# Layer 3/4 attention outputs turned in 32x32 blocks by VectorE, layer 3 input copies on VectorE, elements entering one by one

**Profiler page.** One profiled execution on the slowest core, in us unless ns is written; L12 is line 12 of the kernel. 1 busy time (PEld: TensorE's weight loads), 2 busy tenths in 40 slices (PEclk: granted clock), 3 DMA queues, 4 the chain that ended last, 5 costly groups with the idle time before them and its releaser, 6 DMA issues.

```text
span 535.0 us, 15270 instructions; the slowest of 8 cores (531.0 to 535.0 us)
## 1 busy us (share of the span) xinstructions
PE 500.4 (94%) x6280; PEld 419.7 (78%) x6280; DVE 324.4 (61%) x1066; ACT 300.6 (56%) x882; POOL 167.7 (31%) x330
## 2 busy tenths in 40 slices
PE   4978988999999999999999998999999999999974
PEld 3866776898697899888877777897988779988653
DVE  0665777999424334455887878784772622534875
ACT  1524555477767433568746664575757835347671
POOL 3322312678734001010004421774727401000001
PEclk9989999999999999999999999999999999999998
DMA  8996000010000000010001000000000000000000
GB/s 205 335 333 224 2 2 3 11 26 17 7 1 15 12 1 21 21 32 26 7 18 32 8 11 2 2 2 1 1 4 2 1 1 0 2 3 1 11 1 31
DMA packets 9990, 19.23 MB, mean 36 GB/s; under 512 B 960, under 2 KB 8768, under 8 KB 9024
## 3 DMA queue, kind: packets, MB, share of 16 engines
q1 hardware_dynamic: 9920, 18.25, 10.9%
HBM read 17.20 MB, written 1.05 MB: 34 GB/s over the span
## 4 chain that ended last, share of the span: by engine, by line
PE 62%; DVE 5%; ACT 4%; POOL 2%; issue 1%; ACTq 0%; DVEq 0%; POOLq 0%
PE gen_ps L525 39%; PE gen_ps L517 7%; PE scores_ps L643 3%; PE gen_ps L697 3%; PE scores_ps L621 3%; PE gen_ps L709 3%; PE scores_ps L617 2%; ACT wide L856 1%; POOL prob L1039 1%; ACT probT L831 1%; DVE probT L1150 1%; PE scores_ps L679 1%; ACT probT L834 1%; POOL wide L1025 1%; ACT wide L807 1%
## 5 line engine op out<-in xcount | busy, mean ns | idle before, releaser
L525 PE MATMUL gen_ps<-actT,w_sb 128*128 128x128 f32 x1344 | 171.8, 281 | 10.1 <-DMA w_sb<-weights_dram 7.5
L525 PEld LDWEIGHTS gen_ps<-actT,w_sb 128*128 128x128 f32 x1344 | 160.9, 194 | 18.0 <-issue 8.5
L957 POOL TENSOR_TENSOR rstd<-ve,consts 128x1 f32<-128x1 f32 x56 | 32.3, 579 | 174.1 <-DVE ve L1114 143.9
L1154 DVE TENSOR_REDUCE words<-scores_ps 128x4 f32<-128x512 f32 x96 | 60.5, 682 | 17.3 <-PE scores_ps L621 17.1
L831 ACT ACTIVATE probT<-scores_ps 128x512 f32<-128x512 f32 x96 | 50.8, 609 | 30.8 <-PE scores_ps L679 30.8
L525 PE MATMUL gen_ps<-w_sb,actT 128*128 128x256 f32 x224 | 59.2, 390 | 0.8 <-ACT actT L894 0.7
L525 PE MATMUL gen_ps<-w_sb,wide 128*128 128x256 f32 x256 | 58.1, 380 | 0.4 <-ACT wide L807 0.4
L1039 POOL TENSOR_SCALAR prob<-prob,rden 128x128 f32<-128x128 f32 x128 | 45.6, 376 | 34.7 <-DVE rden L1212 34.3
L525 PEld LDWEIGHTS gen_ps<-w_sb,wide 128*128 128x128 f32 x256 | 47.8, 190 | 6.6 <-ACT wide L807 0.5
L807 ACT ACTIVATE wide<-gen_ps 128x512 f32<-128x512 f32 x48 | 28.7, 597 | 39.5 <-PE gen_ps L697 29.1
L838 ACT ACTIVATE prob<-prob,negmax 128x128 f32<-128x128 f32 x128 | 49.5, 394 | 2.1 <-DVE negmax L1142 2.1
(11 more groups left out here) (122 smaller groups left out, 791.9 us busy)
## 6 DMA issues: line engine op xcount, KB each, us to landing
w_sb<-weights_dram SPq DMA_DIRECT2D x2, 2048.0 KB, 30.3
w_sb<-weights_dram SPq DMA_DIRECT2D x2, 1024.0 KB, 32.8
w_sb<-weights_dram SPq DMA_DIRECT2D x1, 1536.0 KB, 19.9
rows_sb<-rows_dram SPq DMA_DIRECT2D x1, 1408.0 KB, 16.6
w_sb<-weights_dram SPq DMA_DIRECT2D x1, 1280.0 KB, 13.0
out_dram<-res SPq DMA_DIRECT2D x8, 128.0 KB, 1.8
w_sb<-weights_dram SPq DMA_DIRECT2D x3, 256.0 KB, 5.4
actT<-xT_dram SPq DMA_DIRECT2D x5, 128.0 KB, 2.1
```

The lines of the kernel that those rows point to most:

```text
L525: last = nc.tensor.matmul(ps, lhsT(c), rhs(c), start=(c == 0), stop=(c == chunks - 1))
L957: nc.gpsimd.tensor_tensor(dst, src, const("expo")[:, 0:width], ALU.pow)\
L1154: ins = nc.vector.tensor_reduce(top[:, u, :], ps, AX.X, ALU.max, negate=True)
```

**Old kernel.**

- time, three runs: 538.92 us median (537.91 to 538.98)
- the profiled execution: 536.83 us; slowest core's span 535.0 us (cores 531.0 to 535.0)
- TensorE matmul busy: 500.4 us, 94% of the span
- VectorE busy: 324.4 us, 61%
- ScalarE busy: 300.6 us, 56%
- GpSimd busy: 167.7 us, 31%
- granted TensorE clock, mean of a core: 0.989 to 0.998
- chain that ended last: TensorE 62%, VectorE 5%, ScalarE 4%, GpSimd 2%

**Computes.**

```python
x = L0(x, ctx)   # layers 0 and 1 of the kernel: causal self attention, then cross attention,
                 # 16 heads of 16, each with a residual and a layer norm; then a 256-256 MLP and a norm
x = L1(x, ctx, mask)   # layer 2: RMS norm, 16 query heads of 64 on 4 key heads, RoPE; then a gated MLP (1024)

def L2(query, context, ...):                       # layer 3
    q = layer_norm(query, gq, betaq); c = layer_norm(context, gkv, betakv)
    Q, K, V = q @ Wq + bq, c @ Wk + bk, c @ Wv + bv            # 16 heads of 16
    attn = softmax(Q @ K.T / 4)
    return query + (attn @ V) @ Wo + bo

def L3(query, key_in, mask, ...):                  # layer 4
    q, k, v = query @ Wq + bq, key_in @ Wk + bk, key_in @ Wv + bv
    scores = clip(0.5 * scores * mask + 0.5 * scores, -50, 50)
    out = softmax(scores) @ v @ Wo + bo
    return layernorm(query + out) * gamma + beta
```

**Modification.** In layers 3 and 4 VectorE turns the head outputs out of PSUM in 32x32 blocks (step "blocks"), divides by the sums, and turns the quotient again in 32x32 blocks straight into the operand of the product with Wo. "values" writes its columns in another order for these layers, and the rows of Wo and bv are permuted on the host to fit. The bias bv is no longer added to each element: once, TensorE multiplies it by Wo ("bo") and VectorE adds it to the rows bo3 and bo4. The four copies of layer 3's inputs out of PSUM go from ScalarE to VectorE. The steps of all engines stand in a new order, in which the second to fourth element of a group trail the first by more steps, and later elements enter one at a time; the loads of the weights are as before. The core of the diff:

```diff
+        flipped = wide[:, :, FF // 2:FF]
...
+        vb_wide = wide[:, G - 1, 3 * 512:4 * 512].rearrange("p (a c m) -> p a c m", a=2, c=C)
...
+            def output_biases(b):
+
+                pe.wait_ge(sem("vb_wide"), 4)
+                ready("o3")
+                ready("o4")
+                ps = begin("bo", b)
+                for a in range(2):
+                    last = product(ps[:, a * D:(a + 1) * D], lambda c: vb_wide[:, a, c, :],
+                                   lambda c: W(f"o{3 + a}")[:, c, :], C)
+                end(last, "bo", b)
...
+                pairs = ps.rearrange("p (c r e q) -> p c e r q", c=C, r=R, e=PAIR)
                 for u in range(U):
+                    cols = ps[:, u * S:(u + 1) * S] if a < 2 else pairs[:, u // PAIR, u % PAIR, :, :]
                     for k in range(HU):
-                        last = nc.tensor.matmul(ps[32 * k:32 * k + 32, u * S:(u + 1) * S],
-                                                v16[:, b % G, HU * u + k, :], probT[:, slot, u, k, :],
-                                                start=True, stop=True)
+                        last = nc.tensor.matmul(cols[32 * k:32 * k + 32], v16[:, b % G, HU * u + k, :],
+                                                probT[:, slot, u, k, :], start=True, stop=True)
...
                 elif name == "o":
-                    read_out(pe, f"zT{a}", b)
+                    pe.wait_ge(sem(f"turned{a}"), b + 1)
...
-                elif name == "tr" and a == 3:
-                    once(act, sem("su_vecs"), 16)
-                    ps = take(act, "tr3", b)
...
-                            ins = nc.scalar.activation(actT[:, g, at, :], ps[:, at * P:(at + 1) * P], ACT.Identity,
-                                                       bias=col(beta, c), scale=col(gain, c))
...
+            def by_blocks(a, b):
+
+                g = b % G
+                read_out(dve, f"v{a}", b)
+                read_out(dve, f"m{a}", b)
+                cells = flipped[:, g, :].rearrange("p (x w) -> p x w", w=VW)
+                link(nc.vector.reciprocal(rden[:, g, :], cells[:, :, 16]))
+                link(nc.vector.tensor_tensor(zn[:, g, :].rearrange("p (x d) -> p x d", d=16), cells[:, :, 0:16],
+                                             rden[:, g, :].unsqueeze(2).to_broadcast([P, H, 16]), ALU.mult))
+                nc.vector.transpose(actT[:, g, 0:2, :].rearrange("p c s -> p (c s)"), zn[:, g, :])\
+                    .then_inc(sem(f"turned{a}"), 1)
...
+                elif name == "blocks":
+                    ps = take(dve, f"v{a}", b)
+                    release(nc.vector.transpose(flipped[:, g, :], ps), f"v{a}", b)
+                elif name == "attended" and a > 2:
+                    by_blocks(a, b)
...
+                elif name == "tr":
+                    once(dve, sem("su_vecs"), 16)
+                    ps = take(dve, "tr3", b)
...
+                            ins = nc.vector.tensor_scalar(actT[:, g, at, :], ps[:, at * P:(at + 1) * P], col(gain, c),
+                                                          col(beta, c), ALU.mult, ALU.add)
```

More of the change, by code:

```diff
@@ L273 @@
 BANKS = (
-    "0101212112020100012010010211221211211212033030200203223023221323212310312101302102103032023032232301"
-    "0310132321312323123222313102121021203030202323232010102100121033030313013013033012310100101320101230"
-    "2032232230120101020213003303301012233232112121313312310130130301131010330310132032031123121301201102"
-    "120012001010313123210120201321223231213010101323232321010221323323121312312213123132"
+    "0101221012200022220200202202121112121203003022031311313103022313232332103123101203230303202030323202"
+    "3131131213031201310131023223323023200313202313102120111010210123232002302101230301003010131313131013"
+    "3130131302313233113123030131303010030101302313312021023020122112010203320303010301202120120020212013"
+    "03003103012101030121203031020022023202023303030300030"
 )
@@ L727, in tensor_program @@
                     shift(a, b)
+                elif name == "bo":
+                    output_biases(b)
                 elif name == "out2":
@@ L898, in scalar_program @@
                     with_gain("tr2", b, 2, "rms1")
-                elif name == "tr" and a == 3:
-                    once(act, sem("su_vecs"), 16)
-                    ps = take(act, "tr3", b)
-                    for k, (gain, beta) in enumerate((("gq", "betaq"), ("gkv", "betakv"))):
-                        for c in range(C):
-                            at = C * k + c
-                            ins = nc.scalar.activation(actT[:, g, at, :], ps[:, at * P:(at + 1) * P], ACT.Identity,
-                                                       bias=col(beta, c), scale=col(gain, c))
-                    release(ins, "tr3", b)
                 elif name == "x2T":
@@ L1043, in gpsimd_program @@
                     rsqrt(ve[:, g, 0:1], rstd[:, g, 0:1], "ve_4", "rstd_4", b)
-                    once(pool, sem("su_rows"), 16)
+                    once(pool, sem("bo_ready"), 2)
                     nc.gpsimd.tensor_tensor(res[:, g, :], xs[:, g, :], row("bo3"), ALU.add)\
@@ L1209, in vector_program @@
                     scores_out(a, b, u)
+                elif name == "bv":
+                    once(dve, sem("su_vecs"), 16)
+                    for a in range(2):
+                        for c in range(C):
+                            nc.vector.tensor_copy(vb_wide[:, a, c, :], col(f"bv{3 + a}", c).to_broadcast([P, P]))\
+                                .then_inc(sem("vb_wide"), 1)
+                elif name == "bo":
+                    once(dve, sem("su_rows"), 16)
+                    ps = take(dve, "bo", b)
+                    nc.vector.tensor_tensor(row("bo3"), ps[:, 0:D], row("bo3"), ALU.add).then_inc(sem("bo_ready"), 1)
+                    release(nc.vector.tensor_tensor(row("bo4"), ps[:, D:2 * D], row("bo4"), ALU.add), "bo", b)
+                    nc.vector.nop().then_inc(sem("bo_ready"), 1)
                 elif name == "prob_norm":
@@ L1280, in vector_program @@
                                             ALU.subtract, ALU.mult).then_inc(sem("n4"), 1)
+                elif name == "tr":
+                    once(dve, sem("su_vecs"), 16)
+                    ps = take(dve, "tr3", b)
+                    for k, (gain, beta) in enumerate((("gq", "betaq"), ("gkv", "betakv"))):
+                        for c in range(C):
+                            at = C * k + c
+                            ins = nc.vector.tensor_scalar(actT[:, g, at, :], ps[:, at * P:(at + 1) * P], col(gain, c),
+                                                          col(beta, c), ALU.mult, ALU.add)
+                    release(ins, "tr3", b)
                 elif name == "mask4":
@@ L1398, in rows_by_pairs, with rows_by_block @@
     return w.reshape(2, 2, HU, HD, D).transpose(0, 2, 1, 3, 4).reshape(FF, D)
+def rows_by_block(w):
+    return w.reshape((C, PAIR, HU, D // H) + w.shape[1:]).swapaxes(1, 2).reshape(w.shape)
 def by_column(t):
@@ L1446 @@
         "qk3": cat([by_rows(a[l2 + n]) for n in ("Wq", "Wk")], 1), "v3": a[l2 + "Wv"],
-        "o3": a[l2 + "Wo"],
+        "o3": rows_by_block(a[l2 + "Wo"]),
         "qk4": cat([by_rows(a[l3 + n]) for n in ("Wq", "Wk")], 1), "v4": a[l3 + "Wv"],
-        "o4": a[l3 + "Wo"]}
+        "o4": rows_by_block(a[l3 + "Wo"])}
     rows = {"ln1g": a[l0 + "ln1_g"], "ln1b": a[l0 + "ln1_b"], "ln2g": a[l0 + "ln2_g"], "ln2b": a[l0 + "ln2_b"],
@@ L1454 @@
             "bq3": by_rows(a[l2 + "bq"]), "bk3": by_rows(a[l2 + "bk"]),
-            "bv3": a[l2 + "bv"],
+            "bv3": rows_by_block(a[l2 + "bv"]),
             "gq": a[l2 + "gq"], "betaq": a[l2 + "betaq"], "gkv": a[l2 + "gkv"],
@@ L1458 @@
             "bk4": by_rows(a[l3 + "bk"]),
-            "bv4": a[l3 + "bv"]}
+            "bv4": rows_by_block(a[l3 + "bv"])}
     arrays = {
```

**Predicted.** TensorE, with matmuls busy for 94% of the span, was taken to bound the kernel. The sum was 538.9 - 14 (transposes freed) + 1 (bias products) - 2 (end chain) = 524 us, between 515 and 532.

**Effect.** Slower: a run takes 5.2% more time than it did.

| | time, median | lowest to highest | runs |
|---|---|---|---|
| before | 538.35 us | 537.91 to 538.98 | 5 |
| the change | 566.92 us | 562.10 to 585.28 | 5 |

The ratio is 1.0517 (95% interval 1.0495 to 1.0539): 5.2% slower, where 524 us was forecast. The five executions of the change do not agree with each other, because in each of them some of the eight cores ran part of the time at a lower granted clock and others did not; the second measurement further down is needed to read the 566.92. These are the cores of the profiled execution: span and mean granted TensorE clock.

A forecast was written before the change was run, and what follows sets the result against it.

The forecast's parts named there:

- 1 us is given back for the biases: At the start of the kernel, the four small bias products cost about 1 us, once.
- The step that failed besides: Whole-kernel sum: freed TensorE time comes straight off the span, 538.9 - 14 + 1 - 2 = 524 us.
- the order may open a few microseconds: TensorE's idle time: the new order may fill or open a few microseconds of its 35 us.
- The size of the freed work: Layers 3 and 4: removed transposes have 17 us of TensorE busy time, about 14 us counted as truly freed.
- VectorE's cost: VectorE's new turns and copies: at most 31 us, bringing it to about 355 us, off the path in the steady part.
- The end: Last chain, 3.7 us from ScalarE copy to last product: VectorE's turn, division, turn take about 2 us, some 2 us go.
- The strongest counter-case (545 us): Each "o" waits for three dependent VectorE steps; 16 waits of 1.3 us give about 545 us; chance of slower 0.06.

**Why the prediction was wrong.**

**What it said.** 524 us: TensorE bounds the kernel, 96 transposes leave it, about 14 us are freed and 1 us is given back for the biases; VectorE's new work stays off the path; another 2 us go at the end. Measured were 566.92 us, and in a second measurement 540.87 us; before, 538.35 and 538.14 us.

**Main cause of the 566.92 us: a granted clock of 0.81 for 160 us on some cores.** In the profiled execution four cores ran at 0.81 from 95 to 255 us and took 564 to 565 us, the other four were at 1.00 in that time and took 535 to 538 us; 160 x 0.19 = 30 us is the whole difference. The prediction had no term for this. It is not a fixed price of the change: run again unaltered, the kernel took 540.87 us, with the stretch in only 3 of 11 executions (5 of 5 in the first measurement); without it the kernel is 0.42% slower than before. The kernel before showed lowered cores in 1 of 25 executions. The Trainium skill, "TensorE: Matmul & The Clock Gate", Part 1, describes a third clock state of 13/16 that takes a whole die under dense matmuls on its cores and lasts as long as the load. The level agrees (0.81); the rest does not: here two cores of each die were at 0.81 beside two at 1.00, and it ended after 160 us with the load unchanged, so the measurement decides.

**What sets that stretch off is open.** It is neither the block turns nor the input copies on VectorE: the stretch starts at 95 us, and on that core the first copy comes at 158 us and the first block turn at 187 us. With all new operations in the old order no execution showed it, but these were only 4, on another chip than the 3 in 11. With further products in the waits of the start it was absent in 12 executions, but waits put into the kernel before did not bring it (0 of 4), and with the change itself cores went through similar falls to 0.50 and stayed at 1.00 afterwards, four of them in the very execution in which the other four dropped to 0.81. The change makes it likelier by these counts (8 of 16 executions against 1 of 25); by which part of it, no run here settles.

**The step that failed besides: the freed time was subtracted from the end, as if the order stayed as full.** Without the stretch the change is still 2.6 us slower, not 14 us faster. In an execution without it TensorE's busy time fell by 7.5 us on the mean of the eight cores (499.2 to 491.7; 9.8 us on core 7), and its idle time grew by 10.1 us: 7.2 us in the first 110 us, 0.3 us up to 500 us, 2.6 us at the end. The prediction did say that the order may open a few microseconds, but gave that no term. At the start the new order drives the first element ahead while the others trail, so TensorE waits for that element's softmax, copies and residuals: waits ended by ScalarE in the first 110 us are 8.8 to 9.1 us on every core, before 1.9 to 3.8, and 2.1 us with the same operations in the old order; the waits for the copies of the head outputs alone grew from 0.3 to 3.7 us. At the end the wait for the last softmax grew from 1.0 to 4.2 us on most cores. That most of the start is true slack shows in a run that put 53 further products into part of those waits: 8.6 us more TensorE work, 0.9 us more time by the medians (2.4 us in the profiled execution). And the order cannot simply be put back: with the old order and the new operations, placed by a simple rule, the kernel took 566.36 us, as waits ended by VectorE rose from 3.2 to 31.5 us on core 7, 13.8 us (7.6 + 3.9 + 2.3) of them ended by block turns.

**The size of the freed work.** 14 us less 1 us for the biases are 13 us, and that was 3 us too much on core 7 and 5.5 us on the mean of the eight cores. The lines of the removed transposes lost 9.7 + 6.8 = 16.5 us of busy time on core 7 (20.0 to 10.3, 16.4 to 9.6). The line of the bias products gained 2.5 us (58.1 to 60.6), not 1; they ran for 1.96 us at a stretch and waited 1.6 us more for their weights, which is all that the waits for weights grew by on that core (6.4 to 8.1 us). All groups of matmuls together lost 13.5 us (532.5 to 519.0), but the engine only 9.8 us, a slower clock at the end counted in it. Matmuls of neighbouring groups overlap, and part of what a removed group is charged with goes on under the others. The Trainium skill, "Perfetto Trace Analysis", section "Identifying the Most-Contended Engine", says that matmul busy time is no good measure of the distance from the roofline, because pipelined instructions look smaller in the trace. No run here shows that distance; that records overlap this trace shows (532.5 us by group, 499.5 us by engine, before).

**VectorE's cost was right.** 29 us of new work against at most 31 us: 712 ns for a turn of 128x512, 446 ns for 128x256, 402 ns for a copy (287 ns was assumed). In the new order TensorE's idle time between 110 and 500 us grew by only 0.3 us.

**The end: right step, no gain.** The chain from the head outputs to the product with Wo shrank from 3.3 to 2.0 us on core 7. The 2.0 us are as forecast, but only 1.3 us are saved and not 2: the 3.7 us that the forecast started from were those of core 6, whose four transposes took 1.11 us there at a mean granted clock of 0.75, against 0.66 us on core 7 at 1.00. And the products around it slowed by 0.85 + 0.31 us (1.12 to 1.97, 1.15 to 1.46), since the granted clock there was 0.60 instead of 1.00, and 0.1 us is left.

**The strongest counter-case (545 us) named the wrong place.** It had the product with Wo waiting for VectorE's three steps in 16 attentions. Waits for the last of these steps are 1.0 us in all on core 7. A TensorE held up behind a fuller VectorE came with the old order (31.5 us of waits), there mostly at other steps; with the new order TensorE waits most at the start, before any block turn runs.

**What to carry to other kernels.**

Work taken off the busiest engine is a gain only where that engine is full; count its idle time by stretch before and after, start and end apart from the middle, and put a term for a new order into the sum. When the cores of one execution disagree, read the granted clock by core before any line, and run the same kernel again before explaining: here 26 of the 28.6 us were not there the second time. Moving work to a less busy engine may need an order made for it, even where the busy shares say that there is room: here the same operations cost 28 us in the old order and 2.6 us in the new one.

**What was not expected of the hardware.**

- A granted clock of 0.81 for 160 us on cores 0, 1, 4 and 5 at once, with cores 2, 3, 6 and 7 at 1.00 under the same program; it ended with TensorE as busy as before (on core 0 busy without a pause from 250 to 258 us, at 0.81 up to 256 us and at 1.00 from 257 us).
- Two neighbouring cores always fell together: 0 and 1, 2 and 3, 4 and 5, or 6 and 7, one or two such pairs at a time, in all nine executions that showed it.
- A VectorE turn of 128x512 fp32 in 32x32 blocks out of PSUM took 712 ns, hardly more than a plain reduction of the same bank (682 ns). The Trainium skill, "Vector Engine (DVE) Microarchitecture Reference", section 3.8, has this turn at one element per cycle and lane; the trace does not contradict it: from 256 to 512 elements the turn grows by 266 ns, 1.04 ns each, though the one reads SBUF and the other PSUM.
